# Row sums moved to ScalarE, mask terms to GpSimd, and short products padded to 128 rows, in a graph-attention and transformer kernel

### What does this kernel compute?

```python
# graph layer
row_zero = exp_v.sum(-1) == 0
q_exp = jnp.where(row_zero[..., None], 0.0, q[:, None, :])
self_feat = jnp.concatenate([exp_v, q_exp], axis=-1) @ W_self.T + b_self
for d in range(2):
    cond = A.sum(-1)                       # A: mask, 20 neighbours x 11 labels
    vb = A @ w_bias + b_bias
    aff = einsum(q_heads, k_heads) / sqrt(dh)
    aff = where(cond > 0, aff, NEG) + vb   # per head
    w = softmax(aff); out_t = w @ kv; output += out_t @ Wout[d] + bout[d]
x = exp_v + relu(output)
# transformer block, attention's projection
h = attention(layernorm(x) * (1 + scale_msa) + shift_msa)   # ends in  out @ Wproj + bproj
x = x + gate_msa * h
h = layernorm(x) * (1 + scale_mlp) + shift_mlp
```

### What does the change do?

In the graph stage the row sums come from ScalarE (an Identity with an accumulated output over the rows of x as loaded) and one float32 product against the identity matrix, which turns them round; the rows of x have four buffers and are loaded three tiles ahead. The row flags of the next tile are formed right behind the subtraction of the maximum and ahead of the mask sums. Of the mask terms VectorE keeps the two sums, and GpSimd forms open, neg and bias in four operations behind its own work on the next tile. The loop is written out in full and has no counted loops any more. n4 and r4 have 128 rows, of which all but four are zero. In the projection the operands of the bias product (ones2, bias2) and of the z product (zt, heads_r) have 128 rows, the second transposed column follows the first at once, and the low half of the second batch's weights is formed one chunk later on GpSimd. Memsets on GpSimd in setup, graph, attention and projection clear the padding.

```diff
+            nc.gpsimd.memset(raw(r4[:]), 0.0).then_inc(r4_cleared, 1)
...
-        n4 = [m.sb(f"n4{i}", [4, P], F32R) for i in range(2)]
+        n4 = [m.sb(f"n4{i}", [P, P], F32R) for i in range(2)]
...
-            for b in range(B):
-                tiles(eng, NB, 2, lambda t, s: body(t + b * NB, s, b, t))
+            for t in range(NT):
+                body(t, t % 2, t // NB, t % NB)
...
+            def mask_terms(t):
+
+                pool.wait_ge(mask_read, t + 1)
+                if t >= 1:
+                    pool.wait_ge(sub_ready, t)
+                nc.gpsimd.tensor_scalar(open_[:], count[:], 0.0, None, ALU.is_gt).then_inc(terms, 1)
+                nc.gpsimd.tensor_scalar(neg[:], count[:], 0.0, NEG, ALU.is_le, ALU.mult).then_inc(terms, 1)
+                pool.wait_ge(terms, t * 4 + 2)
+                nc.gpsimd.tensor_tensor(neg[:], vb[:], neg[:], ALU.add).then_inc(terms, 1)
+                pool.wait_ge(terms, t * 4 + 3)
+                nc.gpsimd.tensor_scalar(bias[:], neg[:], keep["bb"][:], None, ALU.add).then_inc(terms, 1)
...
                 nc.gpsimd.tensor_tensor(mw[s][:], mf[s][:], keep["wl_bc"][:], ALU.mult).then_inc(mask_ready, 1)
+                if t >= 1:
+                    mask_terms(t - 1)
...
+            def row_sum(t):
+                act.wait_ge(row_loaded[t % 4], (t // 4 + 1) * 16)
+                if t >= 2:
+                    act.wait_ge(n_done, t - 1)
+                if t >= 1:
+                    act.wait_ge(sums_ready, t)
+                nc.scalar.activation(unused[:], xrow[t % 4][:], ACT.Identity, accum_out=sums[t % 2][:]).then_inc(sums_ready, 1)
...
                 nc.scalar.activation(wT[:], p_wT[0:GM], ACT.Identity).then_inc(wT_ready, 1)
+                if t + 2 < NT:
+                    row_sum(t + 2)
...
-                dve.wait_ge(mask_read, t + 1)
-                nc.vector.tensor_scalar(open_[:], count[:], 0.0, None, ALU.is_gt)
-                link(nc.vector.tensor_scalar(neg[:], count[:], 0.0, NEG, ALU.is_le, ALU.mult))
-                link(nc.vector.scalar_tensor_tensor(bias[:], vb[:], keep["bb"][:], neg[:], ALU.add, ALU.add))
...
                 dve.wait_ge(aff_done, t + 1)
+                dve.wait_ge(terms, t * 4 + 4)
...
                 nc.vector.tensor_tensor(a4, a4, of_head(top[:]), ALU.subtract).then_inc(sub_ready, 1)
                 if before(t, NT - 1):
-                    mask_terms(t + 1, 1 - s, t * NL + 4)
+                    row_flags(t + 1, 1 - s)
+                    mask_sums(t + 1, 1 - s)
...
                 if at_least(t, 1):
                     rest(t - 1, 1 - s)
-                if before(t, NT - 1):
-                    row_flags(t + 1, 1 - s)
...
             def row_sums(t, s):
 
+                pe.wait_ge(sums_ready, t + 1)
+                if t >= 1:
+                    pe.wait_ge(n_ready, t)
+                nc.tensor.matmul(p_n[:, 0:P], sums[s][:].to_broadcast([P, P]), ident[:], start=True, stop=True).then_inc(n_done, 1)
+
+            def scores(t, s, b):
+
                 pe.wait_ge(x_split, t + 1)
-                if at_least(t, 1):
-                    pe.wait_ge(n_ready, t)
-                for k in range(2):
-                    for c in range(DC):
-                        last = nc.tensor.matmul(p_n[:, 0:P], onesr[:], xs[s][:, k, c, :], start=k + c == 0, stop=k + c == DC)
-                last.then_inc(n_done, 1)
...
-        bias2 = m.sb("bias2", [2, B, D], F32R)
+        bias2 = m.sb("bias2", [P, B, D], F32R)
-        ones2 = m.sb("ones2", [2, P], F32R)
-        zt = [keep["p_zt"], m.sb("zt1", [2 * H, 512], F32R)]
+        ones2 = m.sb("ones2", [P, P], F32R)
+        zt = [keep["p_zt"], m.sb("zt1", [P, 512], F32R)]
...
-                if i == 1:
+                if i == 2:
                     pool.wait_ge(late_hi, 1)
                     nc.gpsimd.tensor_tensor(W[1][:, 1], scaled[:], W[1][:, 0], ALU.subtract).then_inc(late_w, 1)
...
-                    if nt >= 2:
-                        turn(i - 1, nt - 2)
+                    if nt == 2:
+                        turn(i - 1, 0)
+                        turn(i - 1, 1)
...
-            keep["r4"] = e.sb("r4", [4, B, D + 2 * HM], F32R)
+            keep["r4"] = e.sb("r4", [P, B, D + 2 * HM], F32R)
...
-            keep["p_zt"] = e.sb("zt", [2 * H, 512], F32R)
+            keep["p_zt"] = e.sb("zt", [P, 512], F32R)
...
-            keep["p_heads_r"] = e.sb("heads_r", [2 * H, D], F32R)
+            keep["p_heads_r"] = e.sb("heads_r", [P, D], F32R)
```

More of the change, by code:

```diff
@@ L148, in setup_phase @@
         ld_small, ld_w, ld_k, ld_q, ld_o = [m.sem(x) for x in ("ld_small", "ld_w", "ld_k", "ld_q", "ld_o")]
-        ld_g = m.sem("ld_g")
+        ld_g, r4_cleared = m.sem("ld_g"), m.sem("r4_cleared")
         ld_t = m.sems("ld_t", 3)
@@ L205, in _ @@
             sp.wait_ge(parts_ready, 3)
+            sp.wait_ge(r4_cleared, 1)
             for b in range(B):
@@ L469, in graph_phase @@
         xs = [m.sb(f"xs{i}", [P, 2, DC, P], F32R) for i in range(2)]
-        xrow = [m.sb(f"xrow{i}", [P, D]) for i in range(2)]
+        xrow = [m.sb(f"xrow{i}", [P, D]) for i in range(4)]
+        unused = m.sb("unused", [P, D])
+        sums = [m.sb(f"sums{i}", [P, 1]) for i in range(2)]
         msk = [m.sb(f"msk{i}", [P, MW], I32) for i in range(2)]
@@ L473, in graph_phase @@
         mw = [m.sb(f"mw{i}", [P, MW]) for i in range(2)]
-        onesr = m.sb("onesr", [P, P], F32R)
         zeros = m.sb("zeros", [P, 1, 1])
-        n4 = [m.sb(f"n4{i}", [4, P], F32R) for i in range(2)]
+        n4 = [m.sb(f"n4{i}", [P, P], F32R) for i in range(2)]
         count = m.sb("count", [P, 2 * NONGT])
@@ L494, in graph_phase @@
         loaded = m.sems("loaded", 2)
-        row_loaded = m.sems("row_loaded", 2)
+        row_loaded, sums_ready = m.sems("row_loaded", 4), m.sem("sums_ready")
         stored = m.sems("stored", 2)
@@ L499, in graph_phase @@
             m.sem(x) for x in ("n_done", "n_ready", "aff_done", "aff_read", "sub_ready", "exp_ready")]
-        sf_done, w_ready, wT_done, wT_ready, att_done, x1_ready, mask_read, dv = [
-            m.sem(x) for x in ("sf_done", "w_ready", "wT_done", "wT_ready", "att_done", "x1_ready", "mask_read", "dv")]
+        sf_done, w_ready, wT_done, wT_ready, att_done, x1_ready, mask_read, dv, terms = [
+            m.sem(x) for x in ("sf_done", "w_ready", "wT_done", "wT_ready", "att_done", "x1_ready", "mask_read", "dv", "terms")]
         block = m.block()
@@ L514, in load, with load_row @@
                 sp.dma_start(msk[s][:], io["mask"][bass.ds(t * P, P), :]).then_inc(loaded[s], 16)
-            def load_row(t, s):
-                sp.dma_start(xrow[s][:], io["x"][bass.ds(t * P, P), :]).then_inc(row_loaded[s], 16)
+            def load_row(t):
+                sp.dma_start(xrow[t % 4][:], io["x"][t * P:(t + 1) * P, :]).then_inc(row_loaded[t % 4], 16)
             def store(t, s):
@@ L524, in _ @@
                 load(t, t, 0, t)
-                load_row(t, t)
+                load_row(t)
+            load_row(2)
+            load_row(3)
             def body(t, s, b, tb):
@@ L535, in body @@
                     store(t - 1, 1 - s)
-                    if before(t, NT - 1):
-                        load_row(t + 1, 1 - s)
+                    if t + 3 < NT:
+                        load_row(t + 3)
             per_batch(sp, body)
@@ L545, in _ @@
             nc.gpsimd.memset(zeros[:], 0.0).then_inc(ones_ready, 1)
-            nc.gpsimd.memset(raw(onesr[:]), 1.0).then_inc(ones_ready, 1)
-            pool.wait_ge(ones_ready, 2)
+            for k in range(2):
+                nc.gpsimd.memset(raw(n4[k][:]), 0.0).then_inc(ones_ready, 1)
+            pool.wait_ge(ones_ready, 3)
+            def mask_terms(t):
[8 more added lines that the diff above has]
+                nc.gpsimd.tensor_scalar(bias[:], neg[:], keep["bb"][:], None, ALU.add).then_inc(terms, 1)
             def body(t, s, b, tb):
@@ L560, in body @@
                 nc.gpsimd.tensor_tensor(mw[s][:], mf[s][:], keep["wl_bc"][:], ALU.mult).then_inc(mask_ready, 1)
+                if t >= 1:
+                    mask_terms(t - 1)
             per_batch(pool, body)
+            mask_terms(NT - 1)
         @block.scalar
         def _(act):
+            def row_sum(t):
[5 more added lines that the diff above has]
+                nc.scalar.activation(unused[:], xrow[t % 4][:], ACT.Identity, accum_out=sums[t % 2][:]).then_inc(sums_ready, 1)
+            row_sum(0)
+            row_sum(1)
             def body(t, s, b, tb):
@@ L575, in _, with mask_sums @@
         def _(dve):
-            NL = 6
-            def mask_terms(t, s, first):
-                link = steps(dve, dv, first)
+            NL = 4
+            def mask_sums(t, s):
                 dve.wait_ge(mask_ready, t + 1)
+                if t >= 1:
+                    dve.wait_ge(terms, t * 4)
                 nc.vector.tensor_reduce(count[:], mf[s][:].rearrange("p (k l) -> p k l", l=L), AX.X, ALU.add)
```

(64 more changed lines are left out.)

### Where does the old version spend its time?

The page is one execution under the profiler, slowest core; times in us unless marked ns, Lnnn a source line. Parts: engine busy times, 40 slices in busy tenths (PEclk is TensorE's granted clock), DMA queues, the critical chain, the costliest instruction groups (busy, mean ns, idle before and its releaser), DMA issues. The chain is left out here.

```text
span 3405.7 us, 45573 instructions
## 1 busy us (share of the span) xinstructions
PE 3248.3 (95%) x16980; PEld 2187.3 (64%) x16980; DVE 2004.3 (59%) x3448; ACT 1549.6 (45%) x2815; POOL 1552.0 (46%) x666
## 2 busy tenths in 40 slices
PE   7899978998999999999999999999978699999998
PEld 5688866776555555555555555555445588888887
DVE  2588864443977877877877787787435332222222
ACT  0111124342466666666666666666644432222222
POOL 2233320000477877887887887787762100000000
PEclk9999988998799999999999999999989899999999
DMA  5123233446476676786676787667556421111100
GB/s 191 48 91 96 91 124 139 169 155 178 111 175 158 150 179 165 171 187 160 153 172 166 157 196 168 152 157 180 128 159 206 175 102 41 41 41 34 34 30 14
DMA packets 198849, 446.70 MB, mean 131 GB/s; under 512 B 65871, under 2 KB 87631, under 8 KB 167942
## 3 DMA queue, kind: packets, MB, share of 16 engines
q1 hardware_dynamic: 140006, 250.23, 21.5%
q0 software_dynamic: 18432, 134.23, 19.9%
q10 hardware_dynamic: 40224, 59.78, 7.4%
HBM read 157.39 MB, written 84.44 MB: 71 GB/s over the span
## 5 line engine op out<-in xcount | busy, mean ns | idle before, releaser
L1266 DVE TENSOR_REDUCE att_mx<-att_pM 128x1 f32<-128x512 f32 x2048 | 1252.8, 679 | 332.1 <-PE att_pM L1324 330.8
L1251 ACT ACTIVATE att_prob<-att_pS 128x512 f32<-128x512 f32 x2048 | 1047.1, 618 | 404.5 <-PE att_pS L1371 401.2
L1185 POOL TENSOR_TENSOR att_acc<-att_acc,att_prob 128x2048 f32<-128x2048 f32 x224 | 1032.0, 4607 | 208.3 <-ACT att_prob L1251 197.4
L1371 PE MATMUL att_pS<-att_qs,att_ks 98*128 98x512 f32 x2048 | 849.7, 417 | 2.8 <-ACT att_prob L1251 2.3
L1324 PE MATMUL att_pM<-att_ks,att_qs 96*128 96x512 f32 x2048 | 833.4, 415 | 13.5 <-DMA att_ks<-qk_d 13.4
L1371 PEld LDWEIGHTS att_pS<-att_qs,att_ks 98*128 98x128 f32 x2048 | 385.2, 188 | 360.8 <-issue 202.4
L1339 PE MATMUL att_pO<-att_prob,att_V 128*32 128x512 f32 x4096 | 494.1, 600 | 0.0
L1324 PEld LDWEIGHTS att_pM<-att_ks,att_qs 96*128 96x128 f32 x2048 | 398.7, 195 | 104.9 <-DVE att_mx L1266 40.2
L1852 DVE TENSOR_TENSOR mlp_us<-mlp_tu,mlp_us 128x512 fp32r<-128x512 f32 x128 | 89.6, 700 | 535.7 <-ACT mlp_us L1825 535.7
L1895 PE MATMUL mlp_pu<-mlp_hs,mlp_W 128*128 128x512 f32 x1536 | 370.9, 391 | 19.2 <-DVE mlp_W L1844 19.2
L1914 PE MATMUL mlp_pa<-mlp_W,mlp_us 128*128 128x512 f32 x1536 | 368.8, 389 | 0.0
(11 more groups left out here) (209 smaller groups left out, 2948.6 us busy)
## 6 DMA issues: line engine op xcount, KB each, us to landing
att_gathered<-att_prob POOLq DMA_DIRECT2D x128, 1024.0 KB, 7.9
att_gathered<-att_prob SPq DMA_DIRECT2D x64, 1024.0 KB, 6.2
qk_d<-qkv_qs SPq DMA_DIRECT2D x64, 512.0 KB, 2.7
att_qs<-qk_d ACTq DMA_DIRECT2D x42, 512.0 KB, 7.1
att_ks<-qk_d ACTq DMA_DIRECT2D x42, 512.0 KB, 10.6
gat_xT<-in_xT SPq DMA_DIRECT2D x32, 256.0 KB, 3.1
gat_xrow<-in_x SPq DMA_DIRECT2D x32, 256.0 KB, 2.8
x_d<-gat_x SPq DMA_DIRECT2D x32, 256.0 KB, 2.1
```

The costliest lines, as they stand in the source:

```text
L1185: nc.gpsimd.tensor_tensor(acc[half][:], old[:], new[:], ALU.add).then_inc(added, 1)
L1251: nc.scalar.activation(prob[step % PR][:, c, :], pS[at % 3][:], ACT.Exp, scale=SCALE).then_inc(exp_done, 1)
L1266: nc.vector.tensor_reduce(mx[:, q // 4, q % 4:q % 4 + 1], bank(at)[:], AX.X, ALU.max).then_inc(m_read, 1)
L1371: nc.tensor.matmul(pS[at % 3][:], ks[k][:, h, mt * P:(mt + 1) * P], qs[k][:, h, (2 * half + c % 2) * 512:(2 * half + c % 2 + 1) * 512], st ...
```

### How fast was the old version?

| | before |
|---|---|
| median of the timed runs | 3406.65 us |
| profiled execution: its time, its span | 3407.55 us, 3405.7 us |
| mean granted clock of TensorE | 0.971 |
| 200 to 300 us (graph): busy us of PE, DVE, ACT, POOL in 100 us | 100.0, 85.5, 15.8, 36.2 |
| the same stretch: granted clock | 1.00 |
| 2595 to 2655 us (projection): busy us of PE, DVE, ACT, POOL in 60 us | 54.2, 36.2, 28.4, 17.9 |
| VectorE, per graph tile: count, vb (mask sums) | 0.60, 0.60 us |
| VectorE: open, neg, bias (mean) | 0.65, 0.53, 1.04 us |
| VectorE: row flags; exponent sums, reciprocal, product | 0.33; 0.82, 0.35, 0.83 us |
| projection: PE idle before a product of 128 rows, waiting for GpSimd's low halves | 6.4 us in all |

### Faster or slower?

The kernel now needs 1.8% less time.

The changed kernel takes 3347.39 us (median of 4 runs, 3347.25 to 3347.86) against 3407.31 us before (4 runs): ratio 0.9824, 95% interval 0.9807 to 0.9841, or about 60 us less. The profiled execution has a span of 3346.0 us and a mean granted clock of 0.973 (before: 3405.7 us and 0.971).

What follows compares the result with a forecast made beforehand. TensorE was taken to set the graph stage's pace, with a new VectorE loop as floor at 10.0 us a tile. Graph 34 us plus projection 11 us saved 45 us, giving 3362 us; 3382 us if padding gives nothing, 3412 us at worst.

Steps and rivals of the forecast that it cites:

- TensorE sets the pace of the graph stage, and padding wins back part of 0.9 us: Graph stage: TensorE takes 11.06 us a tile; padding the closing products recovers about 0.5 us of 0.9 us excess.
- A loop through VectorE sets a floor of 10.0 us: Graph tile: row sums through VectorE to transposes 3.9 us, transposes to next row sums about 6.1 us; 10.0 us taken.
- The parts of the graph stage add up: Graph stage, unstated assumption: 0.7 us from row sums and 0.5 us from padding both count, giving TensorE 9.8 us a tile.
- Bias and z products: 8 us: Projection: padding the bias and z products saves some 0.3 us on each of 28 pairs, 8 us.
- Some of this turns into waits for the norm: 2 us off: Projection: part of the 8 us and 5 us gains becomes waits for the norm, leaving 11 us in all.
- The late weight split: 5 us: Projection: the late weight split moved back a chunk frees TensorE from part of its wait for low halves, about 5 us.
- The other side: Graph stage: GpSimd's small mask operations stretch, holding the scores' first operation; tile 11.3 us, kernel 3412 us; no chance given.

### Why was the prediction right, and which of its steps were wrong?

I forecast 3362 us, 45 us less than before. The kernel takes 3347.4 us against 3407.3 us, 60 us less. The direction held and the size came near, but with two errors of opposite sign in the sum: the graph stage gave 27.4 us instead of 34, the projection 28.6 us instead of 11. The last 3.7 us lie in the other stretches, mostly in the qkv stage, which the change does not touch.

**Main cause.** The 60 us come from two stages in equal parts. In the graph stage TensorE's stream of weight loads was full, and the change took from it 0.67 us of row-sum loads a tile (0.97 to 0.30 us) and 0.88 us of excess round the four-row products (0.77 to 0.23 us and 0.68 to 0.34 us). TensorE's own path through a tile fell from 11.06 to 9.60 us by it. A new wait of 0.63 us a tile, 19.6 us in all, for a product of VectorE took part of that back, so that a tile went from 11.12 to 10.24 us on average. In the projection three separate things went: gaps round the short products, a wait for ScalarE and a stand of TensorE with half the clock behind it. Undone one at a time they cost the projection 8.6, 9.9 and 12.8 us.

**TensorE sets the pace of the graph stage, and padding wins back part of 0.9 us.** Right, and the 0.5 us that I took for it was too little: round the short products nothing of the excess was left, though the products with VB behind them took 0.13 us more. The trace shows where it had been. The load stream stood at every step from full-height products to products of 2 or 4 rows and back: 0.35 us ahead of the bias and the self features' product of 512 columns, 0.19 us ahead of the scores' pair of 320 columns; 0.37 us behind the z product of 32 rows and 0.19 to 0.25 us behind the others. It did not stand between 2 and 32 rows. The Trainium skill, on the page "TensorEngine Tiling (Array Packing)", section "Key Properties", says that changing the tiling mode drains TensorE; the gaps agree with it, with 0.35 us to the short height and 0.37 us back from 32 rows.

**A loop through VectorE sets a floor of 10.0 us.** The loop was right, and the 10.24 us that a tile takes are near its forecast length by luck, as both of its halves were off. From the transposes to the next row sums I took 6.1 us; the rows of before have 263.45 - 257.49 = 5.96 us, and after the padding it was 5.59 us. From the row sums through VectorE to the transposes I took 3.9 us; it was 4.64 us on average. The second half was too short because I put VectorE's product of exponents and reciprocals at 0.83 us. It took 1.50 us in the median, because the new order moved it over GpSimd's mask product, and TensorE waited 19.6 us for it. The trace of before had the warning: nine of its 32 products took 0.86 to 1.72 us, each begun beside an operation of GpSimd. With that mask product cut from 440 to 11 columns, VectorE's product took 0.83 us, the wait was 3.7 us and the stage 15.1 us shorter, which is more than the 6.6 us that the stage missed of its forecast. The page "SBUF — State Buffer" of the Trainium skill, section "SBUF: two separate sides", describes a port pair that VectorE and GpSimd share as an exclusive lock, taken also by a VectorE operation with two SBUF inputs against a GpSimd operation that reads SBUF. The trace agrees: in the 20 tiles in which the product started within GpSimd's mask product it ended 0.67 to 0.69 us after it, whether it had started 0.34 or 1.14 us before that end, while VectorE's sums of the same 640 columns, with one input, kept their 0.80 us beside GpSimd.

**The parts of the graph stage add up.** This was a silent step of the sum, and wrong. With only the padding undone, TensorE's loads took 0.88 us a tile more, 28 us in all, and the stage lost 5.2 us; with only the row sums back on TensorE they took 0.67 us a tile more, 21 us in all, and it lost 9.3 us. In both, TensorE was later, VectorE's product met less of the mask product (medians 1.01 and 0.89 us), and the wait shrank to 4.1 and 5.1 us. With the mask terms and row flags back in their old places on VectorE, TensorE waited 20.9 us for the row flags instead, and the stage lost 7.9 us. So whatever is taken from one side of this stage is partly paid back on another.

**Bias and z products: 8 us.** Right in size, with a reading that does not carry it. I compared 0.51 us of a bias product with 0.27 us of a full-height one, but a padded one still takes 0.39 us, since it stands alone where the 0.27 us is that of products that overlap, and the z product takes 0.40 to 0.41 us either way. What went were the stands of the load stream, 0.35 us ahead of each pair and 0.37 us behind it, of which 0.34 us a pair reached a steady chunk (16.41 to 15.05 us for four). With the two products short again the kernel took 3357.3 us, 9.9 us more, 8.6 us of it in the projection.

**Some of this turns into waits for the norm: 2 us off.** It did not: TensorE's products waited 5.3 us for the normalized rows before and 5.6 us after. What grew were the waits of its loads for ScalarE's high halves of the operands, from 1.7 to 5.8 us.

**The late weight split: 5 us.** The mechanism was right and the term too small: with the low half of the second batch's weights formed in its old chunk again the kernel took 3361.1 us, 13.7 us more, 12.8 us of it in the projection. I counted the wait on the first product alone. Behind it came three more short waits for the low halves, and the clock: TensorE stood for 6.2 us, and over the 11 us from 1.5 us before the end of that stand its granted share was 0.54, so products of 0.39 us took 0.79 us (the 1.2 GHz level instead of 2.4 GHz), and twelve loads took 4.59 us instead of 2.68 us.

**The order of the transposes.** It was in the diff and not in my sum. With the second column late again the kernel took 3356.9 us, 9.5 us more. In the kernel before, the transposes of each chunk's fourth column waited for ScalarE to copy the second column out of the same bank, 1.45 us in the chunk shown. The view of waits of before had shown 9.1 us of it for the products and 11.2 us for their loads. I took these for a wait that would grow with a faster TensorE, when the diff had just removed its cause. This omitted term (9.9 us) and the weight split (12.8 us instead of 5) are nearly all of the 17.6 us that the projection gave beyond its forecast; the three effects undone singly add up to 31.3 us where together they made 28.6 us, so they overlap a little.

**The other side.** I feared that GpSimd's small operations would hold the scores' first operation on VectorE and give a slower kernel. They do stretch (the first of them takes 0.89 us in the median where it can take 0.31 us) and VectorE does start that operation about 1 us late. TensorE shows no wait that comes of it: VectorE still has to wait for the next row sums afterwards, 30.4 us in 24 of the tiles.

What stays open: the three parts of the graph stage undone singly make 22.4 us of 27.4 us, and no pair of them was undone together. By the medians of the whole kernel they make 9.5, 8.1 and 9.5 us, 27.0 us in all, with executions up to 8 us apart; so that the parts don't add up is read from the stage's own lengths and its two limits, not from the medians. That VectorE's product is held by GpSimd's operations is shown by the run with the short mask product and by the ends of the products, tile by tile; that a lock on a shared port is the reason is the account of the Trainium skill's page on SBUF, with which they agree.

### What carries over to other kernels?

Read a diff's reorderings with the same care as its removals: a row in the view of waits that names the very operation that is moved is a term of the sum. A stand of TensorE can cost more than its length: behind the one of 6.2 us the products ran at half the clock, while with waits of 0.65 us a graph tile and 0.68 us a projection chunk the granted clock stayed at 1.00. Price the stretch until the granted clock is back at 1.00. Where the time of the engine that was relieved comes close to that of the next loop (here 9.60 and 10.24 us), check what the new order lays side by side on VectorE and GpSimd, and don't expect the gains of the parts to add up.

### What did the runs show of the hardware that I had not expected?

- A step from products of 128 rows to a product of 2 or 4 rows and 512 columns cost the load stream 0.35 us (0.19 us where the short ones had 320 columns), and the step back 0.37 us from 32 rows and 0.19 to 0.25 us from 2 or 4 rows, while full-height products with all but a few rows zero cost no more than others (0.39 us for 512 columns).
- A VectorE product of 640 columns with two SBUF inputs takes 0.83 us alone and up to 1.95 us beside GpSimd's operations: begun within one of them, it ended 0.67 to 0.70 us behind it. A VectorE sum over the same columns, with one input, kept its 0.80 us. GpSimd's comparison of 40 columns took from 0.31 to 0.91 us.
- A ScalarE Identity over 512 columns with an accumulated sum takes 0.62 us, and its read of the sum 0.19 us more; neither held TensorE in the steady tiles.
